# DeepFM forward on one core: packed gather columns shared by all halves of the batch

**Trace summary.** How to read it: one execution, slowest core, us unless ns; L and a number is a source line. 1 busy time by engine, 2 the same in 40 slices (tenths; PEclk the granted TensorE clock), 3 DMA queues, 4 the chain that set the end, 5 groups by cost and what they waited for, 6 DMA issues and landing times.

```text
span 153.8 us, 1592 instructions
## 1 busy us (share of the span) xinstructions
PE 79.6 (52%) x424; PEld 55.9 (36%) x424; DVE 100.3 (65%) x330; ACT 30.9 (20%) x70; POOL 109.5 (71%) x131
## 2 busy tenths in 40 slices
PE   0010000202202003999989997699970299894751
PEld 0000000202202003887757774367540276563421
DVE  5999999999999669908586952666720285631220
ACT  3000000000000001213434444223430033422230
POOL 7777777777777777777777777777777777777400
PEclk9999999999999999999999999779999569999555
DMA  3221111111111111111111111111111111111100
GB/s 84 36 27 16 13 15 13 13 13 13 13 13 13 15 16 19 15 14 13 13 13 13 17 13 15 15 13 15 15 18 14 13 13 13 17 13 13 13 0 2
DMA packets 5533, 2.50 MB, mean 16 GB/s; under 512 B 3580, under 2 KB 5500, under 8 KB 5522
## 3 DMA queue, kind: packets, MB, share of 16 engines
q0 software_dynamic: 3584, 1.90, 11.5%
q1 hardware_dynamic: 1106, 0.48, 1.3%
q10 hardware_dynamic: 832, 0.01, 0.3%
HBM read 2.37 MB, written 0.01 MB: 15 GB/s over the span
## 4 chain that ended last, share of the span: by engine, by line
POOL 67%; issue 22%; PE 4%; DMA 2%; ACT 1%; POOLq 1%; DVE 0%; DVEq 0%
POOL direct L332 36%; POOL pool L332 28%; DMA direct<-in_rows,direct_row 2%; PE sums L793 1%; PE end_bank L807 1%; POOLq L96 1%; PE xt L763 1%; PE sums L788 1%; PE end_bank L815 1%; ACT h L867 0%; ACT ends L873 0%; POOL barrier L313 0%; POOLq L350 0%; POOL low_fields L325 0%; POOL field_no L328 0%
## 5 line engine op out<-in xcount | busy, mean ns | idle before, releaser
L332 POOL DMA_INDIRECT direct<-in_rows,direct_row x64 | 60.6, 946 | 19.5 <-issue 19.2
L332 POOL DMA_INDIRECT pool<-in_rows,pool_row x48 | 45.4, 946 | 14.6 <-issue 14.6
L862 ACT COPY x<-xt 114x512 f32<-114x512 f32 (+2 forms) x33 | 17.2, 521 | 76.7 <-PE xt L763 55.9
L771 PE MATMUL xt<-to_sample,pool 128*114 128x256 f32 x96 | 27.0, 405 | 1.5 <-DVE pool L680 1.3
L793 PE MATMUL sums<-x,w_win 114*82 114x256 f32 x96 | 26.4, 398 | 0.0
L656 DVE TENSOR_SCALAR to_sample<-tables,sample 128x256 f32<-128x256 f32 x48 | 20.8, 476 | 7.0 <-PE xt L771 4.2
L763 PE MATMUL xt<-ident,direct_wide 128*114 128x128 f32 x32 | 8.2, 395 | 25.4 <-DVE direct_wide L693 23.6
L771 PEld LDWEIGHTS xt<-to_sample,pool 128*114 128x114 f32 x96 | 16.7, 187 | 9.3 <-issue 4.4
L793 PEld LDWEIGHTS sums<-x,w_win 114*82 114x82 f32 x96 | 14.8, 156 | 5.4 <-issue 0.3
L763 PEld LDWEIGHTS xt<-ident,direct_wide 128*114 128x114 f32 x32 | 6.3, 266 | 26.1 <-issue 25.1
L674 DVE TENSOR_TENSOR pool<-tables,pool 128x192 f32<-128x192 f32 x24 | 8.5, 354 | 9.9 <-DMA pool<-in_rows,pool_row 6.9
(11 more groups left out here) (125 smaller groups left out, 100.9 us busy)
## 6 DMA issues: line engine op xcount, KB each, us to landing
direct<-in_rows,direct_row POOLq DMA_INDIRECT x64, 2.4
pool<-in_rows,pool_row POOLq DMA_INDIRECT x48, 2.4
idx<-in_r_idx SPq DMA_DIRECT2D x1, 208.0 KB, 2.7
w_win<-in_W SPq DMA_DIRECT2D x6, 24.0 KB
w_rows<-in_W SPq DMA_DIRECT2D x1, 88.0 KB
w<-in_W ACTq DMA_DIRECT2D x1, 8.0 KB
w<-in_W ACTq DMA_DIRECT2D x1, 0.1 KB
w_direct<-in_rows SPq DMA_DIRECT2D x1, 2.8 KB
```

What stands on the lines that cost most here:

```text
L332: nc.gpsimd.indirect_dma_start(out=rows, out_offset=None, in_=rows_dram, in_offset=bass.IndirectOffsetOnAxis(ap=numbers, axis=0)).then_inc ...
L771: last = nc.tensor.matmul(xt[k % 2][0:X_ROWS, j * SPAN:(j + 1) * SPAN], lhsT=pool[:, n, i * PAIR + j, TURN], rhs=to_sample[:, m % AHEAD, j ...
L862: nc.scalar.copy(x[k % 2][0:rows, 0:width], xt[k % 2][0:rows, 0:width]).then_inc(x_kept, 1)
```

**Starting point.**

| | before |
|---|---|
| median of 3 runs | 155.74 us (155.62 to 155.74) |
| the profiled execution: its time, its span | 155.58 us, 153.8 us |
| GpSimd (POOL) busy | 109.5 us (71%) |
| VectorE (DVE) busy | 100.3 us (65%) |
| TensorE (PE) busy | 79.6 us (52%) |
| ScalarE (ACT) busy | 30.9 us (20%) |
| the chain that ended last | GpSimd 67%, issue 22%, TensorE 4%, DMA 2% |

**Task.**

```python
linear_term = fm_bias + lin_w[f_ix, idx].sum(axis=1)
e = fm_emb[f_ix, idx]
s = e.sum(axis=1)
fm_out = linear_term + 0.5 * ((s * s).sum(axis=-1) - (e * e).sum(axis=(1, 2)))
d = dnn_emb[f_ix, idx].reshape(B, F * E)
h = jax.nn.relu(d @ W1 + b1)
h = jax.nn.relu(h @ W2 + b2)
dnn_out = (h @ W3 + b3)[:, 0]
comb = jnp.stack([fm_out, dnn_out], axis=1)
return jax.nn.sigmoid((comb @ Wf + bf)[:, 0])
```

**Modification.** The six packed columns for each half become 45 columns that run through all halves: a column may hold cells of two neighbouring halves, and is then visited once for each of them, the second time from a copy. A half may use the columns around its place at a pace of 90/16 columns for each half. The code lists 53 visits (column, half) for the 45 columns, taken in units of two, the last of one. The window of W1 of a visit depends on column and half, and each distinct window is loaded. VectorE's tables and decoding change with it; a group of moves now covers 12 columns, the last of which is shared with the next group. After the direct gathers of the first eight tiles and the first 12 columns, eight direct gathers come after every 11 columns, and the last two tiles come behind the last column.

```diff
-    HCOLS = 6
-    COLS = 2 * HCOLS
+    COLS = 45
+    GSTEP = COLS // NG
+    GCOLS = GSTEP + 1
+    PACE = 90
     WIN = 6
-    RISE = 4
-    BACK = 2
+    REACH = 23
...
-    def low(c):
-        return min(max(RISE * c - BACK, 0), S - WIN)
+    FIELD_BITS = 5
+    FIRST = 2
+    assert V < KEY and CELLS * KEY < 1 << 24 and TILES % (2 * HT) == 0 and HT * P <= 256
+    assert S <= 1 << FIELD_BITS and NH << FIELD_BITS <= 256 and NG * GSTEP + 1 == COLS
+    assert FIRST + COLS <= SPAN and B * S + COLS * P < 1 << 24
+
+
+    def low(c, h):
+        return min(max((16 * c - PACE * h) // 4 - 1, 0), S - WIN)
+
+    VISITS = [(c, h) for c in range(COLS) for h in range(NH)
+              if c >= -(-PACE * h // 16) - 1 and 16 * c - PACE * h <= 4 * REACH]
+    NV = len(VISITS)
+    SLOT_OF = [VISITS.index((c, h)) for c in range(COLS) for h in [min(h for d, h in VISITS if d == c)]]
+    LOWS = sorted({low(c, h) for c, h in VISITS})
+    assert all(GSTEP * (h // 2) <= c < GSTEP * (h // 2) + GCOLS for c, h in VISITS)
...
-    UNITS_OF = HCOLS // PAIR
     PIECES = [(HT * h, HT) for h in range(NH - 1)] + [(TILES - 2, 1), (TILES - 1, 1)]
     PARTS = PIECES
-    ORDER = [("direct", 0), ("direct", 1), ("direct", 2), ("direct", 3), ("half", 0), ("half", 1), ("direct", 4),
-             ("half", 2), ("half", 3), ("direct", 5), ("half", 4), ("half", 5), ("direct", 6), ("half", 6),
-             ("half", 7), ("direct", 7), ("direct", 8)]
-    UNITS = [(kind, n, i) for kind, n in ORDER for i in range(UNITS_OF if kind == "half" else 1)]
+    EARLY = 4
+    spread_tiles = range(HT * EARLY, TILES - 1)
+    FETCHES, UNITS, waiting = [], [], []
+    for d in range(EARLY):
+        FETCHES += [("direct", t, i) for t in range(HT * d, HT * d + HT) for i in range(DIRECT)]
+        UNITS += [("direct", d, [])]
+    for c in range(COLS):
+        FETCHES += [("column", c, 0)]
+        waiting += [v for v in range(NV) if VISITS[v][0] == c]
+        while len(waiting) >= PAIR or waiting and c == COLS - 1:
+            UNITS += [("visits", 0, waiting[:PAIR])]
+            waiting = waiting[PAIR:]
+        n = HT * DIRECT * (c // GSTEP - 1) if c % GSTEP == 0 and c else 0
+        for j in range(n, min(n + HT * DIRECT, len(spread_tiles) * DIRECT) if c % GSTEP == 0 and c else 0):
+            t = spread_tiles[j // DIRECT]
+            FETCHES += [("direct", t, j % DIRECT)]
+            UNITS += [("direct", d, []) for d, (first, n) in enumerate(PIECES) if j % DIRECT == DIRECT - 1 and first + n - 1 == t]
+    FETCHES += [("direct", TILES - 1, i) for i in range(DIRECT)]
+    UNITS += [("direct", len(PIECES) - 1, [])]
     N = len(UNITS)
-    half_of = [(n if kind == "half" else PIECES[n][0] // HT) for kind, n, i in UNITS]
-    pool_unit = [sum(kind == "half" for kind, n, i in UNITS[:k]) for k in range(N)]
-    opens = [k == half_of.index(h) for k, h in enumerate(half_of)]
-    FINAL = [max(k for k in range(N) if half_of[k] == h) for h in range(NH - 1)] + [N - 2, N - 1]
-    assert all(FINAL[h] < half_of.index(h + 4) for h in range(NH - 4))
+    halves_of = [[VISITS[v][1] for v in vs] if kind == "visits" else [PIECES[n][0] // HT] for kind, n, vs in UNITS]
+    visit_units = [k for k in range(N) if UNITS[k][0] == "visits"]
+    OPENS = [min(k for k in range(N) if h in halves_of[k]) for h in range(NH)]
+    FINAL = [max(k for k in range(N) if h in halves_of[k]) for h in range(NH - 1)] + [N - 2, N - 1]
+    assert sorted(set(FINAL)) == FINAL and UNITS[N - 2][1] == len(PIECES) - 2
+    assert all(k + 3 <= N - 2 for k in FINAL[:-2])
+    assert all(FINAL[h] < OPENS[h + 4] for h in range(NH - 4))
     AHEAD = 4
...
+        pool = sb("pool", [P, NV, SLOT])
...
-            for c in range(HCOLS):
-                sp.dma_start(w1_win[TERMS:X_ROWS, c, 0:D1], W1[low(c) * E:(low(c) + WIN) * E, :]).then_inc(w1_loaded, 16)
+            for i, f in enumerate(LOWS):
+                sp.dma_start(w1_win[TERMS:X_ROWS, i, 0:D1], W1[f * E:(f + WIN) * E, :]).then_inc(w1_loaded, 16)
...
-            full = S // RISE * RISE
-            nc.gpsimd.iota(barrier[:, :, 0:full, :].rearrange("p h (c f) q -> p h c (f q)", f=RISE),
-                           [[PLACES, NH], [P, S // RISE], [0, RISE * HT]], base=0, channel_multiplier=0,
-                           allow_small_or_imprecise_dtypes=True).then_inc(tables_made, 1)
-            nc.gpsimd.iota(barrier[:, :, full:S, :].rearrange("p h f q -> p h (f q)"),
-                           [[PLACES, NH], [0, (S - full) * HT]], base=S // RISE * P, channel_multiplier=0,
+            nc.gpsimd.iota(barrier_16[:], [[PACE, NH], [4, S], [0, HT]], base=15, channel_multiplier=0,
                            allow_small_or_imprecise_dtypes=True).then_inc(tables_made, 1)
             nc.gpsimd.iota(sample_table[:], [[1, SPAN]], base=0, channel_multiplier=0,
                            allow_small_or_imprecise_dtypes=True).then_inc(tables_made, 1)
             nc.gpsimd.iota(own_no[:], [[0, 1]], base=0, channel_multiplier=1).then_inc(tables_made, 1)
-            nc.gpsimd.iota(first_cell[:], [[HCELLS, 2], [0, HCOLS]], base=0, channel_multiplier=0,
-                           allow_small_or_imprecise_dtypes=True).then_inc(tables_made, 1)
-            for first, after, rise in (0, 1, 0), (1, HCOLS - 1, RISE), (HCOLS - 1, HCOLS, 0):
-                nc.gpsimd.iota(low_fields[:, :, first:after, :], [[0, 2], [rise, after - first], [1, WIN]],
-                               base=low(first), channel_multiplier=0, allow_small_or_imprecise_dtypes=True
-                               ).then_inc(tables_made, 1)
-            nc.gpsimd.iota(field_no[:], [[1, S], [0, HT]], base=0, channel_multiplier=0,
-                           allow_small_or_imprecise_dtypes=True).then_inc(tables_made, 1)
+            nc.gpsimd.iota(group_low[:].rearrange("p (g s) -> p g s", g=NG), [[-PACE // 2, NG], [0, SLOTS]],
+                           base=-1 - 4 * FIRST, channel_multiplier=0, allow_small_or_imprecise_dtypes=True
+                           ).then_inc(tables_made, 1)
+            nc.gpsimd.iota(group_32[:].rearrange("p (g s) -> p g s", g=NG), [[2 << FIELD_BITS, NG], [0, SLOTS]], base=0,
+                           channel_multiplier=0, allow_small_or_imprecise_dtypes=True).then_inc(tables_made, 1)
 
             def fetch(rows, numbers, semaphore):
                 nc.gpsimd.indirect_dma_start(out=rows, out_offset=None, in_=rows_dram,
                                              in_offset=bass.IndirectOffsetOnAxis(ap=numbers, axis=0)
                                              ).then_inc(semaphore, 16)
 
-            for kind, n in ORDER:
+            for kind, n, i in FETCHES:
                 if kind == "direct":
-                    t0, tiles = PIECES[n]
-                    gp.wait_ge(direct_made, 1 if n == 0 else 2)
-                    for t in range(t0, t0 + tiles):
-                        for i in range(DIRECT):
-                            fetch(direct[:, t, i, :], direct_row[:, t, i:i + 1], direct_landed[t])
+                    gp.wait_ge(direct_made, 1 if n < HT else 2)
+                    fetch(direct[:, n, i, :], direct_row[:, n, i:i + 1], direct_landed[n])
                 else:
-                    gp.wait_ge(pool_made, n // 2 + 1)
-                    for c in range(HCOLS):
-                        col = n % 2 * HCOLS + c
-                        fetch(pool[:, n, c, LAND], pool_row[:, n // 2, col:col + 1], pool_landed[n * UNITS_OF + c // PAIR])
+                    gp.wait_ge(pool_made, min(n // GSTEP, NG - 1) + 1)
+                    fetch(pool[:, SLOT_OF[n], LAND], pool_row[:, n:n + 1], pool_landed[n])
...
+            step(nc.vector.memset(left_wide[:], 0.0))
...
+            dve.wait_ge(tables_made, 5)
+            step(nc.vector.tensor_scalar(barrier_i[:], barrier_16[:], 4, 7, ALU.logical_shift_right,
+                                         ALU.logical_shift_left))
+            settle()
+            step(nc.vector.tensor_copy(barrier[:], barrier_i[:]))
...
+            step(nc.vector.scalar_tensor_tensor(out=half_low[:], in0=second[:], scalar=-PACE / 4, in1=group_low[:],
+                                                op0=ALU.mult, op1=ALU.add))
+            step(nc.vector.scalar_tensor_tensor(out=half_field[:], in0=second[:], scalar=float(1 << FIELD_BITS),
+                                                in1=group_32[:], op0=ALU.mult, op1=ALU.add))
...
+                if g:
+                    step(nc.vector.tensor_tensor(got[:, g, :, 0], got[:, g, :, 0], got[:, g - 1, :, GSTEP], ALU.add))
+                    settle()
+                n = GSTEP if g < NG - 1 else GCOLS
+                cols = slice(GSTEP * g, GSTEP * g + n)
...
             def match_samples(m):
-                h, first = m // UNITS_OF, m % UNITS_OF * PAIR
+                visits = UNITS[visit_units[m]][2]
                 if m >= AHEAD:
-                    dve.wait_ge(turned, 1 + [k for k in range(N) if UNITS[k][0] == "half"][m - AHEAD])
```

(209 more changed lines are left out.)

87 lines of the change are left out of this document (35 added, 52 removed).

**Forecast.** GpSimd's serial issue of gathers was taken to bound the kernel. Three fewer gathers at 1.25 us gave 155.74 - 3.75 = 151.99 us, less about 0.1, so 151.9 us was predicted, from 151.2 to 153.0.

**Outcome.** New time over old: 0.9771, so faster.

The changed kernel takes 152.1 us (median, 152.07 to 152.22) against 155.7 us before: ratio 0.9771, 95% interval [0.9754, 0.9787], so 3.6 us less. The profiled execution took 152.08 us, its span is 150.3 us.

A forecast was written before the change was run, and what follows sets the result against it.

The forecast's parts named there:

- The count and the price of a gather: GpSimd's serial issue: 48 packed gathers become 45, at 1.25 us per gather, so 3.75 us goes from the path.
- the additions would be hidden: VectorE's extra preparation steps and TensorE's extra visits lie beside the path of gathers; some microseconds of delay are hidden.
- VectorE's row numbers for the second group: Ready at 40.92 us before; the new kernel needs its second group only after 11 columns, so some microseconds' delay is hidden.
- TensorE's five more visits: 53 visits for 48; TensorE, busy 8.25 of 16 us from 112 to 128 us, has room for them.
- The gain in the tail: Last packed unit shrinks to one visit, cutting into 1.47 us of products; direct rows hide most, leaving about 0.1 us.
- The way to slower: A sample finding no place in 45 columns brings 352 fallback gathers, about 440 us, ending near 592 us; slower 0.08.

**Why the prediction was right.**

**The main cause.** GpSimd issues gathers one after the other, 1.25 us each (0.94 us busy and 0.30 us of issue), and the change took three of 112 away: 3.75 us by that cadence, and the whole change measured 3.6 us. It is shown from both sides. With three idle gathers put back into the changed kernel it took 156.11 us, ratio to the old kernel 1.0022 [1.0012, 1.0031]. With three gathers left out of the old kernel, packing and order untouched, it took 151.73 us against 155.71. Sharing columns between halves gains through the count alone.

**The count and the price of a gather** were the term that carried the forecast, 155.74 - 3.75 = 151.99 us, set at 151.9; 152.1 us was measured, inside the range of 151.2 to 153.0. The price was a little low: three gathers were worth 3.98 us when left out of the old kernel and 4.01 us when put back into the new one. Against that, all else that the change adds cost about 0.4 us (156.11 against 155.71 us with 112 gathers in both), where the forecast put it at nothing. The two misses have opposite signs, so that the forecast came within 0.2 us is in part luck; that the count of gathers sets the time is not.

**That the additions would be hidden** held for nearly all of them. VectorE's row numbers for the second group came 3.6 us later, at 44.53 us, and were needed at 59.03. TensorE's five more visits found room: it was busy 80.2 us in all after 79.6, and from 112 to 128 us 13.38 of 16 us after 8.25. The work of three columns on TensorE was worth nothing in the old kernel when it was left out (151.71 against 151.73 us). But VectorE now waits for a packed gather's landing only 3 times (1.9 us in all), where it waited 8 times (6.9 us) before: it keeps up with the gathers with less to spare.

**What the forecast left out** is a loss of 0.6 us before the first packed gather, which started at 45.27 us in place of 44.67. The change moved the clearing of a 128x1312 tile on VectorE from before the first gather to beside the second, which then took 1.24 us in place of 0.94. With the clearing done by ScalarE the second gather took 0.94 us and the kernel 151.74 us, 0.36 less. The rest of the 0.6 us is small: three more gathers beside VectorE's other steps took 1.05, 1.01 and 0.97 us, and the first gather started 0.05 us later and took 0.04 us longer; these were not tried one by one. VectorE's steps had been counted as work beside the path; they can also act on it, by slowing a gather that they overlap.

The Trainium skill, "SBUF — State Buffer", section "Who interferes with whom", says that VectorE's copies, casts and tensor-scalar steps can enter modes in which they hold a port pair that GpSimd needs to write descriptors, and that a VectorE step with at most one SBUF input, outside those modes, does not. By that rule the tensor-scalar steps behind the clearing, at 6.21 and 6.53 us, would be what held up the second gather, rather than the clearing; the trace agrees so far as the first of them did start 0.14 us into the lengthened gather, and no run here separates them from the clearing. The old kernel's trace shows that a clearing is not needed: there a gather took 1.08 us whose start fell into a tensor-scalar step of 0.48 us, begun 0.08 us earlier. Nor does every such step do it: in the new kernel the third gather, at 7.61 us, took 0.94 us beside a tensor-scalar step of 0.34 us that began 0.03 us after it.

**The gain in the tail**, forecast at about 0.1 us, did not come. The last packed unit's products shrank from 1.47 to 0.60 us, and then ScalarE waited 0.66 us for the last tile's rows to land. From the start of the last gather to the issue of the store it is 7.61 us (147.77 - 140.16), after 7.55 (150.97 - 143.42). The store thus moved by 3.20 us, but the span by 3.5: its stretch behind the store's issue went from about 2.8 to 2.5 us. The five other traces have 2.5 to 2.7 us there, so this 0.3 us is not shown to be the change's doing.

**The way to slower** that was named, cells left without a place and 352 gathers of the fallback, did not happen: the trace has 109 gathers.

**What to carry to other kernels.**

Where one engine issues work of fixed cost in an unbroken row, count the issues first: here the count times the cadence gave the gain to within 0.2 us, although VectorE was busy 13.7 us longer. Then look at what the change puts beside the first issues, since a step on another engine can lengthen them without any semaphore between the two; moving it to a third engine was worth a tenth of the gain here. And test a release that the chain names against the cadence of its neighbours before calling it a wait: a gather that starts on the beat, like the one put down to VectorE here, waited for nothing.

**What the runs showed of the hardware.**

Indirect gathers on GpSimd started every 1.25 us, 0.94 us of it busy, through rows of 109 to 112. One grew from 0.94 to 1.24 us beside a clearing of 1.15 us and tensor-scalar steps of 0.28 and 0.53 us on VectorE, with no semaphore between them, and was 0.94 us again with the clearing on ScalarE; another, with no clearing near, took 1.08 us where a tensor-scalar step of 0.48 us was running as it began. Between means of 0.91 and 0.96 TensorE's granted clock did not go with the time: profiled executions with 0.91, 0.937 and 0.959 took 151.79, 151.71 and 151.74 us, and one with 0.947 took 156.35.
